# Head of a two-layer graph kernel: node edge counts from sorted chunks instead of a full histogram, and the layer norm's moments and table rows on two engines

## What was changed

**Loads.** All loads stand on SP's queue, in the order `dst`, the first `dst` of every chunk (`firsts`: 768 + 62 + 1 single numbers), `edge_weight`, `src`, `x` by sevenths (each with a semaphore), the parameters. ACT issues none.

**Counts.** In place of the histogram, each edge's `place` is its node less its chunk's first node; PE spreads the first nodes over the partitions. DVE compares the places with 0 to 11 (`SPAN`), 12 instructions over 128 x 896 numbers, and PE sums each result over the 128 edges of a chunk, 84 products with one column. So `chunk_counts[c, n]` is how many edges of chunk `c` go to its n-th node. Seven DVE products with a one-hot matrix of the first node's high bits, 14 PE products with one of its low bits, a copy by ACT (`moved`), and 23 products with shifted identities bring the counts to the nodes. The histogram stays in the general path, which makes degrees and table again.

**Moments and table rows.** In each seventh DVE takes four blocks (`bn_stats`, `bn_aggr`) and ACT three (sums, then squares). Table rows are relu(x*scale + bias), three blocks of a seventh on DVE and four on ACT, read from `nodes`; POOL's subtraction is gone.

**Tests.** POOL counts violations into one row of 832 in place of 4,672 distances; the limit on a chunk's step (1 to 11 nodes) holds now for all chunks, where before it held for those in tiles. Several semaphores are merged, the codes reuse `place`, and the work on `W1` no longer waits for the codes.

The core of the diff:

```diff
-            for k, (to, of, loaded) in enumerate(((dst_raw, dst, dst_loaded),
-                                                  (weight_raw, edge_weight, weight_loaded),
-                                                  (src_raw, src, src_loaded))):
+            edges(dst_raw, dst, dst_loaded, 1)
+            whole, left = divmod(-(-E // P), P)
+            sp.wait_ge(padded, 2)
+            sp.dma_start(firsts[:, 0, 0:whole],
+                         dst[0:whole * P * P].rearrange("(b p e) -> p b e", p=P, e=P)[:, :, 0],
+                         allow_slow_non_contiguous=True).then_inc(firsts_loaded, 16)
...
+            edges(weight_raw, edge_weight, weight_loaded, 3)
+            edges(src_raw, src, src_loaded, 4)
             for i in range(PARTS):
...
+                sp.dma_start(nodes[:, i * BP:i * BP + n, :],
+                             x[i * BP * P:(i * BP + n) * P, :].rearrange("(b p) f -> p b f", p=P)
+                             ).then_inc(seventh_loaded[i], 16)
...
-            gps.tensor_tensor(z_nodes[:], nodes[:], minus_mean[:].unsqueeze(2).to_broadcast([P, NB, F]), ALU.add
-                              ).then_inc(z_nodes_ready, 1)
...
+            def stats(i):
+                act.wait_ge(seventh_loaded[i], nodes_loaded(i))
+                blocks = range(i * BP + DVE_BLOCKS, (i + 1) * BP)
+                for b in blocks:
+                    last = nc.scalar.activation(z_nodes[:, b, :], nodes[:, b, :], ACT.Identity, scale=1.0 / F,
+                                                accum_out=moments[:, b, 0:1])
+                link(last)
...
+            for n in range(SPAN):
+                vec.tensor_scalar(in_chunk[:, n, :], place[:], float(n), None, ALU.is_equal
+                                  ).then_inc(in_chunk_ready, 1)
...
+            for n in range(SPAN):
+                pe.wait_ge(in_chunk_ready, n + 1)
+                for b in range(PARTS):
+                    at = b * SPAN + n
+                    last = mm(ps_pack[:, at:at + 1], in_chunk[:, n, b * P:(b + 1) * P], ones_b[:, 0:1],
+                              start=True, stop=True)
...
+            for b in range(PARTS):
+                vec.tensor_tensor(counts[:, b, :, :], high_matrix[:, b, :].unsqueeze(1).to_broadcast([P, SPAN, NB]),
+                                  chunk_counts[:, b * SPAN:(b + 1) * SPAN].unsqueeze(2).to_broadcast([P, SPAN, NB]),
+                                  ALU.mult).then_inc(counts_ready, 1)
...
-            with dve.Fori(1, HIST // 2) as i:
-                for slot in range(2):
-                    hist_batch(2 * i + slot, slot)
...
+            for i in range(2, PARTS):
+                last = stats(i)
+            last.then_inc(moments_ready, 1)
+            dve.wait_ge(hist_summed, 1)
+            degrees()
+            scale_rows(0)
+            table_rows(0)
...
             def fast_path():
-                pool.wait_ge(src_copied, 1)
+                pool.wait_ge(fields_copied, 3)
+                pool.wait_ge(table_stored, 16 * PARTS)
```

More of the change, by code:

```diff
@@ new lines, in _ @@
+            for i in range(1, PARTS - 2):
+                stats(i)
+            act.wait_ge(counts_summed, 1)
+            for half in range(2):
+                last = nc.scalar.copy(moved[:, half * HALF_SPAN:(half + 1) * HALF_SPAN, :],
+                                      ps_count[:, half, 0:HALF_SPAN * NB].rearrange("p (n b) -> p n b", b=NB))
+            last.then_inc(moved_ready, 1)
+            for i in range(PARTS - 2, PARTS):
+                stats(i)
+            act.wait_ge(moments_ready, 1)
@@ L1307, in _ @@
[L1307 to L1314 removed]
+            dve.wait_ge(steps_done, 1)
@@ L1778, in _ @@
[L1778 to L1788 removed]
+            turn_table(0)
```

633 lines of the change are left out of this document (370 added, 263 removed).

## The computation

```
h = relu(layernorm(x))
# layer 0, twice: x @ W, then  out = segment_sum((x@W)[src] * dinv[src]*dinv[dst], dst) + b
deg  = segment_sum(ones, dst) + 1 ;  dinv = rsqrt(deg)
x = x + gcn(gcn(h, W1, b1), W2, b2)
# layer 1
h = relu(layernorm(x));  xf = h @ lin1_w
C = 0.5*(cos(edge_weight*pi/5)+1) * (edge_weight < 5)
W = (silu(edge_attr@mlp_w1+b1) @ mlp_w2 + b2) * C
agg = segment_sum(xf[src]*W, dst) / max(cnt, 1)
x = x + silu(agg@lin2_w+lin2_b) @ lin_w + lin_b
```

## Where the time went without the edit

| what | value |
|---|---|
| three runs | 1729.2, 1730.59, 1732.83 us (median 1730.59) |
| the profiled execution | 1727.29 us, its span 1725.5 us |
| busy share of the span | PE 84%, DVE 52%, ACT 42%, POOL 66% |
| 0 to 51.7 us | loads, turning of the edges, tests |
| 51.7 to 163.8 us | histogram on DVE and PE |
| 163.8 to 180.6 us | scales, table rows, stores |
| 180.6 us | POOL's first gather of pass 1 |
| 198.9 us | PE's first window of pass 1 |
| 835.1 us | POOL's first gather of pass 2 |

### Profiler output for the unedited kernel

One profiled execution on the slowest core, in us unless ns is written; L12 is line 12 of the kernel. 1 busy time (PEld: TensorE's weight loads), 2 busy tenths in 40 slices (PEclk: granted clock), 3 DMA queues, 4 the chain that ended last, 5 costly groups with the idle time before them and its releaser, 6 DMA issues.

```text
span 1725.5 us, 37523 instructions
## 1 busy us (share of the span) xinstructions
PE 1448.1 (84%) x12530; PEld 1269.5 (74%) x12530; DVE 895.1 (52%) x2809; ACT 731.4 (42%) x2102; POOL 1130.4 (66%) x1152
## 2 busy tenths in 40 slices
PE   2499478898889889899479999999999789999996
PEld 1388368787878878888478888888888566666665
DVE  1998854454545546454344444544443355555553
ACT  3700565666666666655345434533541111221221
POOL 5600677777777777777576677777767476666661
PEclk9555559999999999999689999999999688898987
DMA  4001324565555545455656775776774233333331
GB/s 113 0 0 31 93 65 145 150 170 150 157 168 151 149 120 143 140 150 167 161 126 166 208 197 151 200 205 160 185 205 109 70 80 82 91 87 89 86 85 34
DMA packets 240087, 217.38 MB, mean 126 GB/s; under 512 B 149290, under 2 KB 194478, under 8 KB 239387
## 3 DMA queue, kind: packets, MB, share of 16 engines
q1 hardware_dynamic: 201935, 139.01, 28.6%
q0 software_dynamic: 35328, 72.42, 16.8%
q10 hardware_dynamic: 2636, 3.59, 0.8%
HBM read 156.60 MB, written 58.31 MB: 125 GB/s over the span
## 4 chain that ended last, share of the span: by engine, by line
PE 57%; DVE 16%; issue 11%; POOL 5%; ACT 4%; DMA 3%; DVEq 1%; SPq 1%; ACTq 1%
PE ps_product L1862 19%; PE ps_banks L1810 8%; PE ps_banks L1822 5%; POOL ring L911 5%; PE ps_pack L1839 4%; PE ps_banks L1912 4%; PE ps_pack L1755 3%; DVE acc L1626 2%; PE ps_banks L1979 2%; PE ps_banks L1827 2%; PE ps_banks L1990 2%; ACT adjacency L1050 1%; PE ps_node L1901 1%; DVE ring L1612 1%; DMA table_in<-node_table 1%
## 5 line engine op out<-in xcount | busy, mean ns | idle before, releaser
L911 POOL DMA_INDIRECT ring<-node_table,src_idx x880 | 866.4, 984 | 410.6 <-issue 255.7
L1862 PE MATMUL ps_product<-adjacency,table_parts 128*128 128x232 bf16 x4116 | 506.4, 268 | 0.0
L1862 PEld LDWEIGHTS ps_product<-adjacency,table_parts 128*128 128x128 bf16 x4116 | 401.8, 103 | 12.0 <-DVE table_parts L1434 0.2
L1050 ACT CAST adjacency<-ps_banks 128x550 f32 x448 | 298.5, 666 | 212.9 <-PE ps_banks L1827 185.5
L1810 PE MATMUL ps_banks<-onehot,ring 128*128 128x64 f32 x1760 | 248.9, 289 | 72.3 <-issue 48.1
L1810 PEld LDWEIGHTS ps_banks<-onehot,ring 128*128 128x128 f32 x1760 | 232.9, 206 | 88.4 <-issue 75.2
L911 POOL DMA_INDIRECT ring<-node_table,packed_src x224 | 213.8, 954 | 126.2 <-issue 58.6
L1423 DVE TENSOR_SCALAR code_onehot<-code_iota,code_T 128x600 bf16<-128x600 bf16 x448 | 168.4, 387 | 145.4 <-PE ps_banks L1827 144.7
L1096 ACT COPY packed_T<-ps_pack 67x64 f32 x832 | 173.3, 208 | 159.9 <-PE ps_pack L1839 55.2
L1822 PE MATMUL ps_banks<-code_onehot,lo_onehot 128*128 128x300 bf16 x896 | 199.8, 308 | 20.5 <-ACT adjacency L1050 19.6
L1839 PE MATMUL ps_pack<-pack_onehot,edge_in 128*67 128x64 f32 x1664 | 147.5, 235 | 15.1 <-ACT packed_T L1096 14.9
(11 more groups left out here) (256 smaller groups left out, 1740.0 us busy)
## 6 DMA issues: line engine op xcount, KB each, us to landing
kept_tiles<-adjacency SPq DMA_DIRECT2D x84, 406.0 KB
adjacency<-kept_tiles SPq DMA_DIRECT2D x84, 406.0 KB
edge_in<-in_edge_attr_dram SPq DMA_DIRECT2D x207, 128.0 KB
ring<-node_table,src_idx POOLq DMA_INDIRECT x880
packed_attr<-packed_T SPq DMA_DIRECT2D x8, 896.0 KB, 6.4
attr_T<-packed_attr SPq DMA_DIRECT2D x56, 128.0 KB, 2.7
node_table<-row_out SPq DMA_DIRECT2D x98, 64.0 KB
ring<-node_table,packed_src POOLq DMA_INDIRECT x224
```

The lines of the kernel that those rows point to most:

```text
L911: gps.indirect_dma_start(to, None, table[c], bass.IndirectOffsetOnAxis(index, 0)).then_inc(gathered[s], 16)
L1050: nc.scalar.copy(adjacency[:, b, :, bass.ds(at, n)].rearrange("p (t b) n -> p t b n", t=2), chunk_banks(m).rearrange("p t (b n) -> p t b n ...
L1862: product = mm(ps_product[:, 0:COLS], table_parts[:, k, part, :], adjacency[:, buffer_of(c, tile), k, :], start=(k == 0 and part == 0), st ...
```

## Measured

Faster: a run takes 6.1% less time than it did.

The changed kernel takes 1627.45 us (median of four runs, 1613.28 to 1637.54), the kernel before 1731.71 (four runs, 1729.2 to 1733.49): a ratio of 0.9392, with a 95% interval of 0.935 to 0.9434. The forecast was 1635, the range 1617 to 1657. Runs over 1.5% above the fastest of their kernel, here 1637.54, are left out of the ratios and of the medians in the last table. The profiled execution took 1629.68, its span is 1627.9; before, the span was 1725.5, so 97.6 us are gone.

The account below looks back on a forecast made before the run. POOL's first gather, held 106.2 us by the table's stores, was taken to set pass 1. Loads, counts, moments, scales, rows and stores moved it from 180.6 to 85.5, 95 us less: 1635 us on the median, range 1617 to 1657.

Parts of the forecast that it names:

- step 1: Head's loads: x behind src no longer delays it by 8.0 us; firsts cost nothing; src cast at 35.5 us.
- step 2: Head's counts: 84 one-column PE products at 105 ns, 8.8 us; done at 46.7, where the histogram ended at 163.8.
- step 3: Head's moments: seven products about 4 us, block pairs 11.5, scan 1.9, step tests 1.3; done at 65.4.
- step 5: Table rows and stores: rows take 11 us where there were 7.1, ending at 79.9; first gather at 85.5.
- step 6: What must not be late: flag at 81, early_done at 99.7, 14.2 us behind the gather, still inside its 16.6.
- What does not lie on it: Head before the change: DVE's flag at 178.55 and early_done after ACT's copy at 197.2 lie off the first gather's path.
- port: POOL's tests hold half a dozen DVE instructions, 8 to 15 us; gather at 97, time 1647; chance 0.13.
- The reckoning that took it for every comparison: Skill's port-lock rule applied to every DVE comparison: gather near 101, time 1651 us; no separate chance given.
- One queue: Loads: the single numbers of firsts cost 21 to 29 us ahead of src; time 1656; chance 0.08.
- more gain: Head: upper PE clock 4.4 us, moments overlap 3, rows 2.6, halves landing sooner about 5; time 1620; chance 0.12.
- Gain given back: Behind the head: PE's first window over 21 us after first gather, or pass 2 exposed; 1650 to 1727; chance 0.02.
- slower: Flag fails when chunk steps are not 1 to 11 nodes; all goes the general path, 39 ms; chance 0.01.

Follow-up runs that it names:

- without the late tests: Changed kernel without POOL's last five tests (nodes per seven chunks, four on active edges), so the flag rests on fewer: 1616.79 us.
- flags apart: Changed kernel with 103-row loads cut into 96 and 7, POOL's test flags in places of their own, square root's table loaded early: 1610.99 us, median of six.
- split halves: Changed kernel with each 103-row load cut into two DMAs, of 96 rows and of 7: 1610.93 us.

## Looking back

### Why the prediction was right, and where its terms were not

The forecast's mechanism held: POOL bounds pass 1, the first gather opens it, and the head's chain of loads, counts, moments, scales, rows and stores sets that gather. The gather came at 81.1 for 85.5, the time at 1627.45 for 1635; 4.4 of that difference are the gather's, and the rest is less than runs of one kernel differ by. But its terms erred in both directions and partly cancelled, so that the sum came this close is in part luck:

| stretch of the path | predicted (us) | measured (us) |
|---|---|---|
| to the cast of `src` | 35.5 | 31.2 |
| to the in-chunk sums read | 11.2 | 6.3 |
| products, moments, scan, step tests | 18.7 | 19.6 |
| scales | 3.5 | 4.1 |
| table rows | 11.0 | 14.1 |
| last rows to first gather | 5.6 | 5.8 |
| sum | 85.5 | 81.1 |

*Loads (step 1).* The term that was mis-sized is `x`'s share of the one engine, "0.2 MB", 8.0 us; the whole step took 12.3 off `src`'s cast (43.54 to 31.21). Its price of 82 ns a packet was read where one engine worked alone. In the kernel before, from 3 to 14 us, `x`'s queue moved 1350 packets of 2 KB in 93.1% of 16 engines' time, 121 ns a packet (0.931 x 16 x 11 us / 1350); the 96 that lie on one engine are 11.7 us. With `x` first again, in packets of 512 bytes, it was 3599 packets in 61.2%, 30 ns each; 384 on one engine are 11.5, and 11.3 were measured. That `firsts` costs next to nothing held: it was in by 5.2 us, and `src` by 13.8 with it ahead, once the halves are split. That the 103 rows go by one engine, one behind the other, was right and is the largest thing the change left lying: 17.4 us of `src`'s cast, 14.8 of the gather. The Trainium skill, "DMA: Bandwidth & Descriptors", section "Why a DMA increments its semaphore by 16 and not by 1", says that 127 partitions put everything on one engine; the runs here agree, for 103 rows: one engine's share of the queue while a load of 103 rows was alone, and 17.4 us less once the rows were split.

*Counts (step 2).* "Their weights are 128 x 128 like the histogram's, so 105 ns each" is the step that failed. They have the same shape, but lie in a row, and cost 30. "This bound falls to half if PE got its upper clock level" failed with it: at either level the histogram's products took 105 ns. What I read as a price for a shape was one for a layout. (The 84 products ran at a granted clock of 1.00; what they would take at 0.50 no run shows.) Of the 6.3 us of this stretch, 1.6 are other tests of DVE's that the sum did not have: the products were done at 35.93, and DVE read the sums at 37.52.

*Moments (step 3).* 28 pairs took 8.2 us (1.17 a seventh), by the number the lower bound of 8.4, not the 11.5 that I took. But the reason for that bound, that the second kind hides behind the first, is not what the rows show, so the match is luck: four of the first kind take 0.86 us, and then, behind them, four of the second 0.38. In a row each kind follows its own sooner than the 295 and 182 ns that the earlier trace rows give for one: the four steps of the first are 0.2 us apart, those of the second 0.07. The seven products take 4.86 us undisturbed where I had about 4, and three of them stood still, 3.5 us together (8.36 against 4.86 without the late tests).

*Table rows (step 5).* ACT's share, 10.88, is the 11 that was forecast. DVE's was put beside it as the shorter; in fact it was the longer, 14.1, since three of its sevenths stood still. With no late tests it is 8.2, and ACT's share ends last.

*What must not be late (step 6).* The flag came at 76.97 for 81, `early_done` behind ACT's copy at 93.4 for 99.7, 12.3 us after the gather for 14.2: no cost, as forecast. The cover was put a little too high: the first window is summed at 97.4 and the 17th gather starts at 102.8, so some 5 us more were free, where the prediction had 7. The flag was nearer to the path than "What does not lie on it" says: if POOL needs 1.78 us from the flag to the gather, as with flags apart (62.60 - 60.82), then in the kernel before it could not have gathered ahead of 180.33 (178.55 + 1.78), and it did at 180.61. With the new flag's shorter reduction, 1.01 us for 5.01, the same estimate gives 78.75 for the changed kernel, 2.4 ahead of its gather.

Of the rivals, *port* was real: it held the path for 6.7 us, as the run without late tests shows, somewhat less than its 8 to 15, and its time of 1647 did not come because the loads and the in-chunk sums gave 9.2 back and the moments 3.3. The Trainium skill's rule ("SBUF — State Buffer", section "SBUF: two separate sides") agrees: it is an exclusive lock, held for a whole instruction, and these runs show it in both directions (DVE's 13.65 behind POOL, POOL's 6.01 behind DVE). The reckoning that took it for every comparison went wrong in who waits: the 12 comparisons took 0.31 us each, and POOL's test was the one that stood still (the one of 208 numbers, 5.37 us, which took 0.72 with flags apart). *One queue* fell with split halves. Of *more gain* three parts came, the products (2.5 us for 8.8), the moments (3.3 less) and the loads (4.3 sooner), the products for another reason than the clock; *port* took about half of it back. *Gain given back* and *slower* did not come. That a measurement tells 0.2%, 3.5 us, from no change was too sharp: the interval of the ratio is 0.4% to either side.

What I had missed altogether lay in my own rows: the 13.65 us were not a risk for the new kernel alone but 10 us of the old one's time, that the change takes away by dropping the subtraction. The forecast had that gain in its sum only because the whole stretch of 112 us went.

Pass 1 takes 648 us in one profile and 655 in another, and POOL's rows say where: with `x` first (648.0) its gathers took 484.3 us and its wait for the table of pass 2 was 13.2, in the changed kernel (654.5) 489.3 and 15.2. Why the same gathers take 1% longer in one execution than in another stays open.

### What to carry to other kernels

A price read from a row belongs to how the operands lie in memory as much as to their shape: before carrying it to another instruction, compare steps on both sides. And it belongs to the traffic that it was read in: a packet of 2 KB took 82 ns while one DMA engine worked and 121 while all did. Where two engines share a port, look for single instructions many times longer than their kind and for what the other engine ran just then, in the kernel before too. And count how many DMA engines a load's rows spread over: `src` was in at 31.2 us with 103 rows in one load and by 13.8 with 96 and 7.

### What the runs showed of the hardware

- A PE product with 128 x 128 bf16 weights in a row takes 27 ns with one column and 41 with 49; weights with a step of 16 numbers take 61, and a step on the moving side as well 97, all at a granted clock of 1.00. The histogram's 105 ns were the same at 0.50 and at 1.00.
- A DVE comparison of 128 x 896 bf16 takes 0.31 us writing in a row and 2.0 us writing with a step of 12 numbers.
- DVE and POOL instructions that both work in SBUF can stand still behind each other, and the waiting one does not always get in between two of the other's: DVE's instruction that began at 61.89 waited for POOL's test and then for the 10.66 us subtraction directly behind it, and POOL's test of 208 numbers took 25.75 us beside the twelve comparisons that write with a step.
- BN_STATS ran at 0.21 us a block beside POOL's tests and without them, and ACT's rows at 0.39 beside them, while DVE's scalings of rows stood still.
- Packets of 2 KB took 121 ns each while `x`'s load kept all 16 DMA engines busy, and 82 ns where one engine worked alone.
